# A four-layer graph network on eight cores: transitions reordered, two more masks made by TensorE, and no score product in the third bank where a unit opens

## The diff under test

- Layer 0 to 1: two score products of layer 1 and their maxima come ahead of the second half's norm rows; the low parts of keys and queries come behind them; the transposes and the ReLU go by pairs of tiles in banks 3 and 7 of their own. The copies that stack the operands of layer 1 start with the high parts.
- Layer 1: at a step that opens a unit, a score product whose turn falls on the third working bank is put off to the next step.
- Layer 1 to 2 and 2 to 3: statistics, transposes and ReLU of the second half go by pairs, and ACT makes its centred rows instead of DVE; in layer 2 the value projection and its gating go by pairs too. Numbers of `WARM` products change.
- Layers 2 and 3: steps 8 and 9 join `FUSED`; the exponent of step 10 (and 11) comes ahead of a division; in layer 2 the last exponent comes ahead of the ELU.

```diff
-ACT_ROWS = ((2, 0),)
+ACT_ROWS = ((2, 0), (2, 1), (3, 1))
+BY_PAIRS = ((1, 1), (2, 1), (3, 1))
+STATS_BY_PAIRS = ((2, 1), (3, 1))
 DVE_MASK = ()
 POOL_TILES = (2,)
-FUSED = (0, 1)
+FUSED = (0, 1, 8, 9)
...
+HELD_BANK = {("QK", 1, 1, 0): 4, ("QK", 0, 1, 0): 3, ("QK", 0, 1, 1): 4, ("T", 1, 0): 5, ("TP", 1, 1, 0): 3, ("TP", 1, 1, 1): 7, ("QK", 1, 1, 1): 4, ("V", 1, 0): 6,
+             ("V", 1, 1): 5, ("V", 0, 0): 5, ("QK", 0, 0, 1): 6,
+             ("SB", 2, 0): 4, ("SB", 2, 1): 7, ("SB", 3, 0): 4, ("SB", 3, 1): 7}
...
-    put(("QK", 1, 1, 0), ("QK", 1, 0, 0), ("LN", 1, 1), ("QL", 1, 1, 0), ("QL", 1, 0, 0), ("V", 1, 0), ("FOLD",), ("WARM", 5, 4))
-    put(("NR", 1, 1), ("T", 1, 1), ("FOLD2",), ("BIAS", 0), *s1(1, 0, 0, 0), ("WARM", 2, 4), ("QK", 1, 1, 1), *s1(1, 0, 1, 0))
-    put(*s1(1, 0, 2, 0), *s1(1, 0, 3, 0), ("V", 1, 1), *s1(1, 0, 0, 1), *s1(1, 0, 1, 1), ("WARM", 3, 3), *s1(1, 0, 2, 1))
-    put(*s1(1, 0, 3, 1), ("WARM", 5, 3), ("M", 1, 0), ("QL", 1, 1, 1), ("VL", 1, 0), ("VL", 1, 1))
+    put(("QK", 1, 1, 0), ("QK", 1, 0, 0), ("LN", 1, 1), ("V", 1, 0), *s1(1, 0, 0, 0), *s1(1, 0, 1, 0), ("FOLD",), ("WARM", 4, 3))
+    put(("NR", 1, 1), ("TP", 1, 1, 0), ("TP", 1, 1, 1), ("FOLD2",), ("BIAS", 0), ("QL", 1, 1, 0), ("QL", 1, 0, 0))
+    put(("QK", 1, 1, 1), *s1(1, 0, 2, 0), *s1(1, 0, 3, 0), ("V", 1, 1), *s1(1, 0, 0, 1), *s1(1, 0, 1, 1), ("WARM", 3, 3), *s1(1, 0, 2, 1))
+    put(*s1(1, 0, 3, 1), ("WARM", 4, 3), ("M", 1, 0), ("QL", 1, 1, 1), ("VL", 1, 0), ("VL", 1, 1))
...
         while waiting and (owed >= 1 or waiting[0][0] == "M"):
+            turn = sum(x[0] in ON_WORK_BANKS and x not in HELD_BANK for x in sched) % WK
+            if opens and s < steps - HT and waiting[0][0] == "S1" and turn == WK - 1:
+                break
...
-            put(("LN", 2, 1), ("WARM", 12), ("NR", 2, 1), ("T", 2, 1), ("WARM", 3), *g[0][0][2:], g[1][0][0], ("V", 2, 1))
+            put(("LN", 2, 1), ("WARM", 12), ("NR", 2, 1), ("TP", 2, 1, 0), ("TP", 2, 1, 1), ("WARM", 2), *g[0][0][2:], g[1][0][0],
+                ("VP", 1, 0), ("VP", 1, 1))
             put(("SC", 2, 1), ("SA", 2, 0), ("V2", 0), ("LN2", 1), *g[1][0][1:3], ("WARM", 13), ("SV", 2, 1), ("SB", 2, 1))
             put(("WARM", 13), ("N2", 1), *g[0][1], ("V2", 1), ("C", 2, 0), g[1][0][3], ("CM", 2, 0), ("CB", 2, 0))
         else:
             put(("T", 3, 0), ("WARM", 9), ("ELU", 1), ("LN", 3, 1), ("NR", 3, 1), ("SC", 3, 0), ("V", 3, 0), ("SV", 3, 0))
-            put(("T", 3, 1), ("SB", 3, 0), ("VC", 3, 0), *g[0][0][0:3], ("WARM", 2), ("SC", 3, 1), ("SV", 3, 1), ("WARM", 1))
-            put(("SB", 3, 1), ("SA", 3, 0), g[0][0][3], ("V", 3, 1), *g[0][1], ("WARM", 2), ("C", 3, 0), g[1][0][0])
+            put(("TP", 3, 1, 0), ("TP", 3, 1, 1), ("SB", 3, 0), ("VC", 3, 0), *g[0][0][0:3], ("WARM", 6), ("SC", 3, 1), ("SV", 3, 1), ("WARM", 2))
+            put(("SB", 3, 1), ("SA", 3, 0), g[0][0][3], ("V", 3, 1), *g[0][1], ("WARM", 5), ("C", 3, 0), g[1][0][0])
...
-        ahead[10] = [("DIV", layer, 0, 0), *exponent(10), ("DIV", layer, 0, 1), *exponent(11), *exponent(12)]
+        ahead[10] = [*exponent(10), ("DIV", layer, 0, 0), *exponent(11), ("DIV", layer, 0, 1), *exponent(12)]
         ahead[11] = [("POS", 0)] * (layer == 2) + exponent(13)
         ahead[12] = exponent(14)
-        ahead[13] = [("ELU", 0)] * (layer == 2) + exponent(15)
+        ahead[13] = exponent(15) + [("ELU", 0)] * (layer == 2)
...
-            if s == T:
-                put(("CB", layer, 1))
+            if s == (T if layer == 2 else T + 1):
+                put(("CM", layer, T), ("CB", layer, 1), ("CM", layer, T + 1))
...
+            def stack_high(i, hf, h):
+
+                sp.wait_ge(hi_ready, nth("QK", 1, i, hf))
+                rows, dst = slice(h * DH, (h + 1) * DH), (st_q, st_k)[i][h]
+                for n in (0, 1) if i == 0 else (0, 2):
+                    sp.dma_start(dst[n * DH:(n + 1) * DH, cols_of(hf)], high1[i][rows, cols_of(hf)])\
+                        .then_inc(st_in[i][h][hf], 16)
+
+            def stack_low(i, hf, h):
+
+                sp.wait_ge(qk_ready, nth("QL", 1, i, hf))
+                rows, dst = slice(h * DH, (h + 1) * DH), (st_q, st_k)[i][h]
+                n = 2 if i == 0 else 1
+                sp.dma_start(dst[n * DH:(n + 1) * DH, cols_of(hf)], low1[i][rows, cols_of(hf)])\
+                    .then_inc(st_in[i][h][hf], 16)
+
             def stack(i, hf, h):
-
-                sp.wait_ge(qk_ready, nth("QL", 1, i, hf))
-                high, low, dst = high1[i], low1[i], (st_q, st_k)[i]
-                rows = slice(h * DH, (h + 1) * DH)
-                for n, src in enumerate((high, high, low) if i == 0 else (high, low, high)):
-                    sp.dma_start(dst[h][n * DH:(n + 1) * DH, cols_of(hf)], src[rows, cols_of(hf)])\
-                        .then_inc(st_in[i][h][hf], 16)
+                stack_high(i, hf, h)
+                stack_low(i, hf, h)
...
-            for h in range(2):
-                stack(1, 0, h)
-                stack(0, 0, h)
-            for h in range(2):
-                stack(1, 1, h)
+            stack_high(1, 0, 0)
+            stack_high(0, 0, 0)
+            stack_low(1, 0, 0)
+            stack_low(0, 0, 0)
+            stack_high(1, 1, 0)
+            stack(1, 0, 1)
+            stack_low(1, 1, 0)
+            stack(0, 0, 1)
+            stack(1, 1, 1)
...
+            def transpose_pair(layer, hf, pair):
+                bk = take("TP", layer, hf, pair)
+                for n in range(2):
+                    t = hf * HT + 2 * pair + n
+                    pe.wait_ge(ln_ready, HT * (nth("NR", layer, hf) - 1) + 2 * pair + n + 1)
+                    last = pe.transpose(bk[:, tile_cols(n)], hn[:, t], ident_f[:])
+                last.then_inc(wk_full, 1)
...
+            def project_pair(hf, pair):
+                bk = take("VP", hf, pair)
+                pe.wait_ge(h_ready, turned(2, hf, pair))
+                for n in range(2):
+                    last = pe.matmul(bk[:, tile_cols(n)], h_t[:, tile_cols(hf * HT + 2 * pair + n)], w_sb["v2"][:],
+                                     start=(n == 0), stop=(n == 1), skip_group_check=True)
+                last.then_inc(wk_full, 1)
...
+                if (i, hf) == (1, 1) and layer == 1:
+                    pe.wait_ge(qk_ready, nth("QL", 1, 1, 0))
+                    for pair in range(2):
+                        pe.wait_ge(h_ready, turned(1, 1, pair))
+                        at = slice(pair * 2 * P, (pair + 1) * 2 * P)
+                        last = pe.matmul(bk[:, at], weight[:], h_t[:, HALF + at.start:HALF + at.stop], start=(pair == 0),
+                                         stop=(pair == 1), skip_group_check=True)
+                    last.then_inc(wk_full, 1)
+                    return
...
             def negative_rows(layer, hf):

-                act.wait_ge(var_ready, nth("LN", layer, hf))
                 for n in range(HT):
                     t = hf * HT + n
+                    if n % 2 == 0:
+                        act.wait_ge(var_ready, counted(layer, hf, n // 2 if (layer, hf) in STATS_BY_PAIRS else 1))
...
+            def rectify_pair(layer, hf, pair):
+                bk = full("TP", layer, hf, pair)
+                at = hf * HALF + pair * 2 * P
+                act.activation(h_t[:, at:at + 2 * P], bk[:, 0:2 * P], ACT.Relu,
+                               scale=-1.0 if (layer, hf) in ACT_ROWS else 1.0).then_inc(h_ready, 1)
...
                 wait_rows(dve, layer, hf)
-                for n in range(HT):
-                    last = dve.bn_stats(stats[:, hf, n], x_sb[:, hf * HT + n])
-                last.then_inc(stat_s, 1)
-                dve.wait_ge(stat_s, nth("LN", layer, hf))
-                for n in range(HT):
-                    last = dve.bn_aggr(mean_var[:, hf, n], stats[:, hf, n])
-                last.then_inc(var_ready, 1)
+                pairs = 2 if (layer, hf) in STATS_BY_PAIRS else 1
+                for pair in range(pairs):
+                    tiles = range(pair * 2, pair * 2 + 2) if pairs == 2 else range(HT)
+                    for n in tiles:
+                        last = dve.bn_stats(stats[:, hf, n], x_sb[:, hf * HT + n])
+                    last.then_inc(stat_s, 1)
+                    dve.wait_ge(stat_s, counted(layer, hf, pair if pairs == 2 else 1))
+                    for n in tiles:
+                        last = dve.bn_aggr(mean_var[:, hf, n], stats[:, hf, n])
+                    last.then_inc(var_ready, 1)
...
+            def gate_pair(hf, pair):
+
+                bk = full("VP", hf, pair)
+                dve.wait_ge(shift_ready, 1)
+                dve.wait_ge(folded, 1)
+                dve.wait_ge(gate_s, hf + 1)
+                for n in range(2):
+                    t = hf * HT + 2 * pair + n
                     last = dve.scalar_tensor_tensor(out=raw[:, t], in0=bk[:, tile_cols(n)], scalar=gate[:, t:t + 1],
```

(49 more changed lines are left out.)

## What the kernel has to compute

```python
for layer in range(4):
    h = jnp.maximum(_layernorm(x), 0.0)          # x: (8, 1024, 128)
    # 0: e = (h @ Ws) @ (h @ Wt).T ; softmax(where(adj > 0, e, -9e15)) @ (h @ Wc)
    # 1: 4 heads: softmax(where(adj, Q @ K.T / sqrt(32), -inf)) @ V ; @ Wo.T + bo
    # 2: h = layernorm((h * node_weights + node_bias + h) @ W) * gamma + beta
    #    e = leaky_relu(s1[:, None] + s2[None, :], 0.2) ; elu(softmax(masked e) @ h + h)
    # 3: Wh = h @ W ; e as in 2 from Wh ; softmax(masked e) @ Wh
    x = x + out
```

## Where the time went without the edit

| what | value |
|---|---|
| median of 3 runs | 219.69 us (219.06 to 219.85) |
| the profiled execution | 218.77 us, its span 217.0 us |
| cores, first to last instruction | 215.6 to 217.0 us |
| mean granted PE clock of the cores | 0.998 to 1.000 |
| busy: PE / DVE / POOL / ACT | 186.9 / 172.2 / 127.2 / 104.8 us |
| layer 1, window 67 to 139 us | score maxima, key scores and values interleaved |

### One profiled run, no edit

How to read it: one execution, slowest core, us unless ns; L and a number is a source line. 1 busy time by engine, 2 the same in 40 slices (tenths; PEclk the granted TensorE clock), 3 DMA queues, 4 the chain that set the end, 5 groups by cost and what they waited for, 6 DMA issues and landing times. The chain is left out here.

```text
span 217.0 us, 4945 instructions; the slowest of 8 cores (215.6 to 217.0 us)
## 1 busy us (share of the span) xinstructions
PE 186.9 (86%) x1709; PEld 126.2 (58%) x1731; DVE 172.2 (79%) x511; ACT 104.8 (48%) x161; POOL 127.2 (59%) x119
## 2 busy tenths in 40 slices
PE   6768889989999989888989989799998879787693
PEld 6435557658543436444546666556587766576683
DVE  2769994486699679778887887898998988999842
ACT  2175557433326544544555757221365734555461
POOL 3443465270643977878786599045488962038690
PEclk9999999999999999999999999999999999999999
DMA  4999200000111122100000000000000000000001
GB/s 120 250 328 309 40 0 3 3 2 0 33 44 42 44 52 53 37 0 3 3 2 3 0 3 3 0 0 3 2 0 0 3 0 0 6 0 0 24 27 48
DMA packets 8632, 8.08 MB, mean 37 GB/s; under 512 B 2208, under 2 KB 7584, under 8 KB 8608
## 3 DMA queue, kind: packets, MB, share of 16 engines
q1 hardware_dynamic: 8608, 7.76, 12.8%
HBM read 5.65 MB, written 0.52 MB: 28 GB/s over the span
## 5 line engine op out<-in xcount | busy, mean ns | idle before, releaser
L1431 POOL TENSOR_TENSOR p_lo<-p 128x1024 f16<-128x1024 f32 (+1 forms) x36 | 59.6, 1664 | 30.3 <-ACT p L938 30.1
L938 ACT ACTIVATE p<-bank 128x1024 f32<-128x1024 f32 (+1 forms) x48 | 42.2, 882 | 35.1 <-PE bank L663 22.4
L1469 POOL TENSOR_TENSOR p<-p,mask_t 128x512 f32<-128x512 f32 x28 | 32.3, 1180 | 15.7 <-DVE p L1310 15.3
L816 PE MATMUL bank<-v,adj_sb 128*128 128x129 f32 x256 | 35.5, 285 | 5.4 <-ACT adj_sb L968 4.7
L816 PEld LDWEIGHTS bank<-v,adj_sb 128*128 128x128 f32 x256 | 30.9, 191 | 9.8 <-issue 5.5
L1191 DVE CUSTOM_DVE_ANT_0 junk<-bank,mask_a 128x512 bf16<-128x512 f32 x40 | 26.4, 688 | 9.5 <-PE bank L619 8.8
L968 ACT ACTIVATE adj_sb<-p,s_col 128x512 f32<-128x512 f32 x32 | 23.1, 721 | 21.3 <-POOL p L1469 16.3
L1191 DVE CUSTOM_DVE_ANT_0 junk<-bank,mask_a,mx_half 128x512 bf16<-128x512 f32 x40 | 28.6, 748 | 3.4 <-PE bank L619 2.0
L1310 DVE SCALAR_TENSOR_TENSOR p<-adj_sb,s_fall,bank 128x512 f32<-128x512 f32 x28 | 19.8, 742 | 1.1 <-PE bank L799 1.1
L708 PEld LDWEIGHTS bank<-v,p 128*128 128x128 bf16 x256 | 16.4, 97 | 7.1 <-issue 4.8
L708 PE MATMUL bank<-v,p 128*128 128x66 f16 x256 | 18.4, 191 | 2.3 <-DVE p_lo L1197 0.7
(11 more groups left out here) (156 smaller groups left out, 366.7 us busy)
## 6 DMA issues: line engine op xcount, KB each, us to landing
adj_sb<-in_adj SPq DMA_DIRECT2D x8, 512.0 KB, 10.9
x_sb<-in_x SPq DMA_DIRECT2D x2, 256.0 KB, 4.0
st_k<-high SPq DMA_DIRECT2D x16, 32.0 KB, 1.8
st_q<-high SPq DMA_DIRECT2D x16, 32.0 KB, 1.9
out<-x_sb SPq DMA_DIRECT2D x4, 128.0 KB, 1.8
w_v<-in_v SPq DMA_DIRECT2D x4, 64.0 KB, 6.8
st_k<-low SPq DMA_DIRECT2D x8, 32.0 KB, 1.9
st_q<-low SPq DMA_DIRECT2D x8, 32.0 KB, 1.9
```

What stands on the lines that cost most here:

```text
L816: last = pe.matmul(bank[:, bk, col:col + VW], p_gat[:, gat_step(layer, s) % P_PLACES, tile_cols(n)], values[:, kt], start=first, stop=(kt ...
L938: act.activation(p32[:, at, 0:width], flat, ACT.Exp, scale=scale).then_inc(exp_done, 1)
L1431: pool.tensor_tensor(p_lo[:, at, cols], p32[:, at, cols], p_hi[:, at, cols], ALU.subtract)\
L1469: pool.tensor_tensor(at, at, mask_t[:, kt, cols_of(hf)], ALU.add).then_inc(zm_pool, 1)
```

## On the chip

The edit cost 3.8% of the run time.

The changed kernel takes 227.38 us (227.25 to 233.22, 4 runs) against 219.38 us (217.89 to 219.85) for the kernel before in the same comparison: ratio 1.0375, 95% interval 1.031 to 1.0439. It is 8.0 us slower, not 2.5 us faster.

The account below looks back on a forecast made before the run. No engine was taken to bound the whole kernel: DVE and PE together pace layer 1, the rest are chains. Gains of 3.0 us, less 0.5 us for added PE products and later waits, gave 217.2 us from 219.69, between 215.4 and 219.4.

Parts of the forecast that it names:

- The opening of layer 1: From layer 0: two early score products and low parts fill DVE's gaps before row maxima, gaining 0.9 of 1.92 us.
- Layer 1: Where units open, three openings each lose one early score product; putting such products off was to gain 0.3 us.
- The strongest way to the other side: Late low parts delay stacked operands; new bank rotation costs layer 1 2 us, other gains shrink: 220.9 us; slower 0.07.
- Layer 1 to 2: Norm's rows leave DVE and half the gating overlaps the second projection; with ACT's rows slower, a gain of 0.9 us.
- Layer 2: With the ELU behind the last exponent and two masks off POOL, the division comes 0.6 us earlier, bounded by DVE.
- Layer 2 to 3: At this transition no gain was claimed, because spread products still queue behind transposes.
- Layer 3: Only the start of PE's last 64 products can move, held by the first division: 0.3 us gain, not 1 us.

## Looking back

### Why the prediction was wrong

The main cause: the change gave one projection of layer 1 a bank of its own, which shifted the rotation of the three working banks by one place, and moved the low part of the first query behind the norm's rows. With the two folding products taken out of the rotation and nothing else of the change undone, the kernel fell from 227.38 to 219.62 us, the time of the kernel before (219.90 us beside it). PE's new wait of 3.41 us was gone, its waits of 0.96 and 1.15 us in layer 1 were back at 0.35 and 0.55 us, and all three new falls of its clock were gone.

- **The opening of layer 1, forecast at −0.9 us, measured +3.93 us on core 0.** This is the step that failed. The prediction looked at DVE, where two early row maxima do fill a gap, and did not follow the rotation on PE. The folding product now shares a bank with the first query projection, so PE stood for 3.41 us (the early wait) until DVE had made that query's low part, and held up the transposes behind it. Then the granted clock fell to 0.50, and on core 1 four filling products took 1.87 us where they take 1.02 at the full clock. With the wait gone the opening took 14.09 us against 14.55 before, a gain of 0.46 us: the forecast gain was there, at half the size, since DVE still waited 0.46 and 0.96 us ahead of row maxima where it had waited 0.87 and 1.04.
- **Layer 1, forecast at −0.3 us, measured +3.63 us.** Two units open a bank that a product had just been given: PE waited 0.96 us where it had waited 0.35, and 1.15 us where it had been 0.55. The clock fell behind both, and the falls are what it costs: with PE kept busy in the early wait, core 0 had both waits and no fall, and layer 1 took 71.12 us, against 71.50 with the old banks. The rule that puts a score product off was forecast to gain; on the old banks it cost 0.82 us (55.87 against 55.05 us from the first to the last division), and the kernel without it took 218.58 us against 219.62.
- **The strongest way to the other side, named at 220.9 us,** had the rotation in it as waits at the full clock worth 2 us. It left out the early wait and the clock. With PE kept busy in the early wait, core 0 kept its full clock and still lost 3.64 us against the kernel before in these two stages; in the changed kernel the clock took another 3.92 us there. The Trainium skill states in "TensorE: Matmul & The Clock Gate", section "What's actually happening", that the clock is halved when PE has been idle and released by activity. The traces agree as far as this: with 15 products that nobody reads in the early wait, the fall behind it was gone on all eight cores and the kernel was 4.15 us faster.
- **Layer 1 to 2 (norm's rows off DVE, gating by pairs), forecast at −0.9 us, measured −0.14 us.** The gating did start 1.1 us earlier after the head rows, as said. It was lost at the next step: the sum that makes the score columns took 0.90 us and not 0.17, until POOL's product had ended. The forecast counted DVE's durations as fixed. POOL's product ended at 154.06 us (152.80 + 1.26) and DVE's sum at 154.08 (153.18 + 0.90). The Trainium skill, "SBUF — State Buffer", section "Who interferes with whom", says that a DVE instruction with two inputs in SBUF contends with a GpSimd one that reads SBUF, and calls the port pair that they share an exclusive lock. The trace agrees. The same sum for the first half, the one that releases the bank at unit 6, took 0.49 us and ended 0.02 us after a product of POOL's.
- **Layer 2, forecast at −0.6 us, measured −1.33 us** (21.53 to 20.20 us from its first exponential to the first division of its second half). The mechanism was right: the last exponent ahead of the ELU, two masks off POOL. The term was sized by DVE's own work, with the ELU at 2.47 us; the ELU took 1.82 us in its new place.
- **Layer 2 to 3, forecast at nothing, measured +0.36 us** (13.61 to 13.97 us). DVE no longer makes the norm's rows and reached its first maxima for layer 3 0.25 us sooner, though it waited 1.12 us for their products, but then waited 0.52 us for the score columns from PE.
- **Layer 3, forecast at −0.3 us, measured −0.42 us** (21.53 to 21.11 us). PE's last 64 products started 1.2 us earlier after the layer's first exponential (11.8 us against 13.0), but had four gaps, the largest of 0.52 us for the first division, which stands behind one more exponent: the limit was named, and it took about two thirds of the gain.

Behind layer 1 the forecast of −1.8 us met −1.53 us, but that is luck: two of its terms missed by 0.76 and 0.36 us one way and the others by 0.73 and 0.12 us the other. The sum failed on the two terms in front. On core 0 the stages add up to +6.0 us, and its span grew by 6.3 us (215.6 to 221.9 us). The chip's time is that of the slowest core, which in the executions of 227.25 to 227.49 us had a mean granted clock of 0.962, against 0.977 on core 0 of the profiled one. In the profiled execution two cores had 0.962, with spans of 224.4 and 224.7 us: their clock fell once more, in layer 0, and stayed low for 6.8 us instead of 3.4 at the opening of layer 1. What decides on which core that happens is not settled by these runs.

### What to carry to other kernels

When buffers are handed out by turns, taking one item out of the turns moves every later item: list, before and after, who shares a bank with whom and whose release each one waits for. Follow the order on the engine that works in order and is nearest its limit, not only on the one whose gap is filled. And price a new wait of PE together with the slower products that may follow it: here layer 1 took 73.70 us with the clock's falls behind two waits of about 1 us, and 71.12 us on the same core with the same waits and no fall. Where the wait can't be removed, filling it with products that nobody reads can pay.

### What the runs showed of the hardware

- The same wait doesn't always bring a fall of the clock. With 15 products that nobody reads put into the early wait, the wait of 1.15 us at unit 6 was followed by a granted clock of 0.50 for 3.4 us on four cores and by none on the other four. Nor does every wait of that length: the kernel before has waits of 1.24 and 1.14 us in layer 3, on core 1, and no fall there. The Trainium skill says in "TensorE: Matmul & The Clock Gate", section "What's actually happening", that the window in which PE's activity is watched runs freely and isn't reset when a kernel starts. That could make the same wait count differently from core to core; no run here tests it.
- A wait need not be long. With the folding products moved behind the second half's keys, three waits of 0.48, 0.32 and 0.59 us within about 4 us were followed by a fall on three of eight cores, and the low clock then lasted 10 to 20 us there, with PE 98 to 100% busy. Why it lasted so long is open.
- With the folding products out of the rotation, two of eight cores fell to 0.50 at 17 us, in layer 0, and ended that layer 2 us later (54.0 to 54.2 us against 51.6 to 52.3). In the changed kernel four cores did. The change touches nothing there, and the profiled execution of the kernel before had no such fall; single cores of its other executions show a mean clock of 0.992 and spans near 218 us, about what one fall of 3.4 us would give (an estimate: 3.4 us at half the clock in 218 us).
